# Who adds up attention's weights: the running sums move from POOL's loop to VectorE's step

## Chip, cores and metric

One Trainium2 chip, all 8 cores, one program on each. The metric is the device time of the slowest core in microseconds. Four cores share a sequence; each core works on 256 query tokens of its own and on all 1024 tokens of its sequence as keys.

## What is computed

A macaron block on x (2 sequences, 1024 tokens, 512 wide): half of a mixture-of-experts feed-forward, attention with 16 heads of 32, and the feed-forward again. Attention is what matters here; it is written as a scan over 8 blocks of 128 keys:

```python
for k_j, v_j in blocks:                       # 8 blocks of 128 keys
    s = q @ k_j.T * scale
    m_ij = max(s)                             # maximum of each query in this block
    p = exp(s - m_ij); l_ij = sum(p)
    m_new = maximum(m, m_ij)
    beta = exp(m_ij - m_new); alpha = exp(m - m_new)
    l_new = alpha * l + beta * l_ij           # running sum of weights
    out = alpha * l / l_new * out + beta * l_ij / l_new * (p @ v_j)
```

The kernel uses final maxima: with `beta_j = exp(m_j - m_final)` and the weight `w_j = beta_j * l_j` of a block, the output is the sum over j of `w_j * (p_j @ v_j)` divided by the sum over j of `w_j`. These two sums over the 8 blocks are what the change is about.

## The kernel before, in words

Each engine runs a program of its own, in the order in which it is written; semaphores tie them together. First comes the feed-forward over 1024 tokens (about 45 to 205 us of the profile), then the keys, queries and values, then attention's steps (about 274 to 386 us), the output projection, and the feed-forward for the core's own 256 tokens.

Attention has 4 groups of 4 heads, and 8 steps in each: `STEPS` is 32, step = 8 * g + kt, one step for each block of keys. For step s:

- TensorE (L1930 on) runs `attend(s - 1)` (L1891, matmuls at L1902: weighted values and sums of weights, 16 matmuls of 256 columns), the units of the step, and `scores(s + 1)` (L1914). `attend(s)` waits until the bank used two steps before was drained (`block_drained`).
- ScalarE (L1064 on) takes the exponentials (L1069) and its part of the units.
- VectorE (L1541 on) takes the first maximum of the step, then `weigh(s - 1)`, then in two places `invert` or `output` of the group before, then the other units, then a split of weights in some steps (`STEP_SPLITS`).

Here "the weigh of step s" is the one that runs in step s, so `weigh(s - 1)`. The units of a step (`step_units`, L169 on) prepare the next groups. A "max" unit is one matmul of scores (L1874) and one reduction of its bank to block maxima (L1466); 2, 2, 3, 3, 3 and 3 of them stand in the first six steps of groups 0 to 2. A "K" unit (12 matmuls, L1592; high part on ScalarE, L1012; low part on VectorE, L1450) stands in steps 1 and 4 of groups 0 and 1. "beta" units (8 transposes in four units, L1882, copied by ScalarE at L1035) stand in the first step of groups 1 to 3, and "maxT" units (L1887, cast by VectorE at L1475) in the seventh step of groups 0 to 2. Units take the PSUM banks 0 and 7 in turn, and each waits until the one before it in its bank was drained. After the last maximum of a group VectorE runs `negate` (L1486 to L1493). Group 3 has no maxima.

`weigh` (L1497) multiplies the sums of weights and the weighted values of one block by beta: L1509 and L1511. In the first block of a group the products go straight into `weight_total` and `weighted`, in the others into `block_weight` and `term`, two buffers each. From there POOL adds them: its loop stands at L819 to L832, two additions for each of the 28 other steps, L828 and L831. The profile names buffers by the memory that they reuse: `weight_total` and `weighted` read as `x_sb`, `block_weight` as `bias`. `invert` (L1514, reciprocal at L1516) and `output` (L1518, L1522 to L1524) finish a group in steps 1 and 2 of the next; both wait for the sums. After its loop POOL waits for the stores of the second feed-forward (`rows_stored(1)`), which come after attention.

## Time and profile before

| | us |
|---|---|
| median of 3 runs | 491.58 (490.85 to 492.38) |
| the profiled execution, its own time | 493.1 |
| its span on the slowest core (core 2) | 491.3 |
| spans of the other cores | 484.5 to 489.9 |

The span is the time from the first to the last instruction of the slowest core; 1.8 us lie around it. The granted clock of TensorE is 0.919 of full speed over the span on core 2, and 0.922 to 0.933 on the others. In the rows below PE is TensorE, PEld its weight loads, DVE VectorE, ACT ScalarE, POOL GpSimd. A timeline row has the start, the time taken, the engine, the line, the operation with its tiles, and in square brackets the idle time of the engine before it and what ended it. A count of x3 merges three instructions that follow one another. All rows are of core 2 unless they say otherwise.

### The profile page before, as it was taken

Reading aid. Unit: us, or ns where it says so; the run is one execution under the profiler, and the core shown is the slowest. Engines: PE = TensorE matmul, PEld = TensorE weight load, DVE = VectorE, ACT = ScalarE, POOL = GpSimd, SP = SyncE. Lnnn points to the kernel's source line nnn. Section 1 sums busy time; section 2 is a strip of 40 time slices with the busy share of each in tenths; the row PEclk is TensorE's granted clock in tenths of the full one; section 3 lists DMA queues with packets and bytes.
Section 4 is the critical chain, followed back from the end, with each engine's and each line's share of the span. In section 5 each row is a group of like instructions: output and inputs, shape, how many; then the busy total and the mean of one; then the engine's idle time right before and its main releaser. Section 6 shows DMA issues by size and latency. Waiting matters only on the chain.

```text
span 491.3 us, 7959 instructions; the slowest of 8 cores (484.5 to 491.3 us)
## 1 busy us (share of the span) xinstructions
PE 402.2 (82%) x2892; PEld 316.0 (64%) x2892; DVE 328.0 (67%) x711; ACT 219.4 (45%) x350; POOL 136.7 (28%) x137
## 2 busy tenths in 40 slices
PE   4826999999989992666899998887979777878984
PEld 4524788888888891564787755554545666767872
DVE  3885775665564542699264376977877646998777
ACT  1633554445445434134314426236366026765750
POOL 0005153254243202114010034232355303363310
PEclk9776999999999998579799999999599987997999
DMA  7973564665574222847246222146202012899632
GB/s 212 326 204 79 205 189 162 204 209 191 170 256 149 72 65 100 257 138 134 65 107 183 53 67 62 46 140 183 109 21 88 33 43 65 222 288 297 237 125 84
DMA packets 23490, 71.72 MB, mean 146 GB/s; under 512 B 4958, under 2 KB 7646, under 8 KB 20880
## 3 DMA queue, kind: packets, MB, share of 16 engines
q1 hardware_dynamic: 19232, 59.43, 39.7%
q0 software_dynamic: 4208, 11.66, 8.2%
q8 instruction: 27, 0.44, 0.4%
q14 instruction: 23, 0.19, 0.1%
HBM read 54.17 MB, written 9.44 MB: 129 GB/s over the span
## 4 chain that ended last, share of the span: by engine, by line
PE 50%; DVE 23%; DMA 11%; issue 6%; ACT 6%; POOL 2%; SPq 0%; DVEq 0%; POOLq 0%; ACTq 0%
PE ps L1592 28%; DMA rows<-h_rows,token_row 4%; PE ps L1902 4%; DVE gu_lo L1105 3%; PE ps L1874 3%; PE ps L1731 3%; DMA gu_raw<-w_gu 3%; DMA pair<-y_rows 2%; DVE x_sb L1412 2%; PE ps L1683 2%; DVE block_max L1466 2%; PE ps L1603 2%; DMA x_sb<-x 2%; DVE stats L1131 2%; ACT gu_hi L846 1%
## 5 line engine op out<-in xcount | busy, mean ns | idle before, releaser
L1105 DVE TENSOR_TENSOR gu_lo<-gu_raw,gu_hi 128x704 fp32r<-128x704 f32 (+1 forms) x69 | 68.3, 1024 | 18.0 <-ACT gu_hi L846 17.8
L724 POOL DMA_INDIRECT rows<-h_rows,token_row x31 | 41.0, 1321 | 78.4 <-DVE result_row L1242 61.2
L846 ACT ACTIVATE gu_hi<-gu_raw 128x704 fp32r<-128x704 f32 (+1 forms) x80 | 56.3, 753 | 6.2 <-issue 3.2
L1466 DVE TENSOR_REDUCE block_max<-ps 128x4 f32<-128x512 f32 x64 | 41.9, 687 | 23.1 <-PE ps L1874 22.6
L734 POOL DMA_INDIRECT y_rows<-y_sb,result_row x22 | 23.4, 1062 | 115.0 <-ACT y_sb L929 108.6
L929 ACT ACTIVATE y_sb<-ps 128x512 f32<-128x512 f32 (+1 forms) x32 | 16.6, 517 | 71.8 <-PE ps L1592 52.5
L828 POOL TENSOR_TENSOR x_sb<-x_sb,bias 128x256 f32<-128x256 f32 x28 | 20.6, 734 | 95.1 <-DVE bias L1509 94.0
L1069 ACT ACTIVATE pair<-ps 128x1024 f32<-128x1024 f32 x32 | 32.6, 1022 | 28.8 <-PE ps L1914 28.6
L1592 PE MATMUL ps<-gu_hi,rowsT_hi 128*128 128x352 f32 x192 | 43.9, 351 | 0.9 <-issue 0.9
L1592 PE MATMUL ps<-gu_hi,rowsT_lo 128*128 128x352 f32 x192 | 39.1, 326 | 0.0
L1592 PE MATMUL ps<-gu_lo,rowsT_hi 128*128 128x352 f32 x192 | 39.0, 325 | 0.0
L1609 PE MATMUL ps<-const 128*128 128x128 f32 x112 | 20.5, 367 | 19.3 <-DVE x_sb L1414 12.2
L1310 DVE TENSOR_TENSOR rowsT_lo<-ps,rowsT_hi 128x512 fp32r<-128x512 f32 x24 | 16.5, 689 | 28.4 <-ACT rowsT_hi L899 28.4
L1609 PEld LDWEIGHTS ps<-const 128*128 128x128 f32 x112 | 20.0, 279 | 19.8 <-DVE x_sb L1414 12.6
L1592 PEld LDWEIGHTS ps<-gu_hi,rowsT_lo 128*128 128x128 f32 x192 | 32.6, 191 | 0.0
L1592 PEld LDWEIGHTS ps<-gu_lo,rowsT_hi 128*128 128x128 f32 x192 | 32.6, 191 | 0.0
L1874 PE MATMUL ps<-kst,qst 96*128 96x512 f32 x64 | 27.6, 475 | 5.7 <-DVE block_max L1466 4.0
L1592 PEld LDWEIGHTS ps<-gu_hi,rowsT_hi 128*128 128x128 f32 x192 | 31.0, 195 | 1.9 <-issue 1.3
L1124 DVE TENSOR_TENSOR dn_lo<-dn_raw,dn_hi 128x768 fp32r<-128x768 f32 x32 | 29.7, 951 | 0.0
L1592 PE MATMUL ps<-dn_hi,actsT_hi 128*128 128x512 f32 x72 | 22.4, 419 | 6.7 <-DVE actsT_lo L1334 6.7
L855 ACT ACTIVATE dn_hi<-dn_raw 128x768 fp32r<-128x768 f32 x32 | 26.0, 841 | 3.3 <-DMA dn_raw<-w_dn 3.3
L1683 PE MATMUL ps<-const,rows 128*128 128x128 f32 (+1 forms) x124 | 19.2, 281 | 7.7 <-DMA rows<-h_rows,token_row 3.9
(177 smaller groups left out, 822.8 us busy)
## 6 DMA issues: line engine op xcount, KB each, us to landing
gu_raw<-w_gu SPq DMA_DIRECT2D x16, 1408.0 KB
dn_raw<-w_dn SPq DMA_DIRECT2D x16, 768.0 KB, 7.5
pair<-y_rows SPq DMA_DIRECT2D x10, 512.0 KB, 4.5
gu_raw<-w_attn SPq DMA_DIRECT2D x4, 1024.0 KB
kst<-kT_hi SPq DMA_DIRECT2D x62, 64.0 KB, 2.0
x_sb<-x SPq DMA_DIRECT2D x4, 512.0 KB, 8.3
kst<-kT_lo SPq DMA_DIRECT2D x31, 64.0 KB, 2.0
h_rows<-h_sb SPq DMA_DIRECT2D x6, 256.0 KB, 7.7
```

Of the source, the lines that this page charges most:

```text
L724: nc.gpsimd.indirect_dma_start(out=rows[0:rows_of_block, slot, :], out_offset=None, in_=h_rows, in_offset=bass.IndirectOffsetOnAxis(ap=tok ...
L734: nc.gpsimd.indirect_dma_start(out=y_rows, out_offset=bass.IndirectOffsetOnAxis(ap=result_row[:, e, k:k + 1], axis=0), in_=y_sb[:, slot, : ...
L846: nc.scalar.activation(gu_hi[:, j % 2, cols], gu_raw[place][:, cols], ACT.Copy).then_inc(gu_hi_done, 1)
L855: nc.scalar.activation(dn_hi[:, j % 2, cols], dn_raw[:, j % 2, cols], ACT.Copy).then_inc(dn_hi_done, 1)
L1069: nc.scalar.activation(probsT[:, step % 2, :, :].rearrange("p h q -> p (h q)"), ps[:, banks, :].rearrange("p b q -> p (b q)"), ACT.Exp, sc ...
L1105: v.tensor_tensor(gu_lo[:, j % 2, cols], gu_raw[raw_place(j)[0]][:, cols], gu_hi[:, j % 2, cols].bitcast(F32), ALU.subtract).then_inc(gu_l ...
L1124: v.tensor_tensor(dn_lo[:, j % 2, cols], dn_raw[:, j % 2, cols], dn_hi[:, j % 2, cols].bitcast(F32), ALU.subtract).then_inc(dn_lo_done, 1)
L1466: v.tensor_reduce(block_max[:, q, half * HALF_BLOCKS:(half + 1) * HALF_BLOCKS, h], bank.rearrange("p (j k) -> p j k", k=P), AX.X, ALU.max) ...
L1592: mm = pe.matmul(to, lhs(c, a), rhs(c, b), start=n == 0, stop=n == len(parts) - 1)
L1609: pe.matmul(ps[:, WARM_BANK, 0:P], ident, ident, start=True, stop=True)
L1683: mm = pe.transpose(ps[:, ROWS_BANK, c * many:(c + 1) * many], rows[0:many, slot, c * P:(c + 1) * P], ident[0:many, 0:many])
L1874: mm = pe.matmul(bank, qst[0:STACK, g * HG + h, q * P:(q + 1) * P], kst[0:STACK, g % 2, h, half * BANK:(half + 1) * BANK], start=True, sto ...
```

## The change

POOL's loop is dropped. VectorE gets a function `add_up(step)` with the same two additions, the same semaphores, and no wait for the products themselves except `block_drained` between the two additions. It is called with the step before, behind the last unit of each step and ahead of the split of weights, and once more after the last weigh.

```diff
@@ POOL @@
             pool.wait_ge(bias_added, 1)
-            for step in range(STEPS):
-                g, kt = divmod(step, TT)
-                if kt:
-
-                    done = g * (TT - 1) + kt - 1
-                    pool.wait_ge(weight_ready, step + 1)
-                    if done:
-                        pool.wait_ge(totals_added, done)
-                        pool.wait_ge(terms_added, done)
-                    nc.gpsimd.tensor_tensor(weight_total[:, g % 2, :], weight_total[:, g % 2, :], block_weight[:, step % 2, :],
-                                            ALU.add).then_inc(totals_added, 1)
-                    pool.wait_ge(block_drained, step + 1)
-                    nc.gpsimd.tensor_tensor(weighted[:, g % 2, :], weighted[:, g % 2, :], term[:, step % 2, :],
-                                            ALU.add).then_inc(terms_added, 1)
             rows_stored(1)
@@ VectorE @@
+            def add_up(step):
+
+                g, kt = divmod(step, TT)
+                if kt:
+                    done = g * (TT - 1) + kt - 1
+                    if done:
+                        dve.wait_ge(totals_added, done)
+                        dve.wait_ge(terms_added, done)
+                    v.tensor_tensor(weight_total[:, g % 2, :], weight_total[:, g % 2, :], block_weight[:, step % 2, :],
+                                    ALU.add).then_inc(totals_added, 1)
+                    dve.wait_ge(block_drained, step + 1)
+                    v.tensor_tensor(weighted[:, g % 2, :], weighted[:, g % 2, :], term[:, step % 2, :],
+                                    ALU.add).then_inc(terms_added, 1)
+
@@
                 for u in step_units[step]:
                     if u not in first:
                         unit(u)
+                if step:
+                    add_up(step - 1)
                 if step in STEP_SPLITS:
                     split_gu(*STEP_SPLITS[step])
             weigh(STEPS - 1)
+            add_up(STEPS - 1)
             invert(GROUPS - 1)
```

VectorE's order from the end of step 1 to the weigh of step 3, before (L1509 and L1511 are a weigh, L1466 a maximum):

```order
L1466 TENSOR_REDUCE block_max<-ps 128x4 x2
L1509 TENSOR_TENSOR bias<-ps,x_sb 128x256
L1511 TENSOR_TENSOR term<-ps,bias 128x256
L1466 TENSOR_REDUCE block_max<-ps 128x4 x3
L1509 TENSOR_TENSOR bias<-ps,x_sb 128x256
```

And now, where the lines are 14 lower up to the weigh (L1495 and L1497 the weigh, L1452 a maximum) and L1508 and L1511 are the two additions:

```order
L1452 TENSOR_REDUCE block_max<-ps 128x4 x2
L1495 TENSOR_TENSOR bias<-ps,x_sb 128x256
L1497 TENSOR_TENSOR term<-ps,bias 128x256
L1452 TENSOR_REDUCE block_max<-ps 128x4 x2
L1508 TENSOR_TENSOR x_sb<-x_sb,bias 128x256
L1511 TENSOR_TENSOR x_sb<-x_sb,term 128x256
L1452 TENSOR_REDUCE block_max<-ps 128x4
L1495 TENSOR_TENSOR bias<-ps,x_sb 128x256
```

A pair of additions now stands behind the last maximum of step 2 and ahead of the first of step 3, and so on.

VectorE's order from the casts of maxT in step 14 to the first maximum and the weigh of step 16, before (L1105 is a split of weights):

```order
L1475 CAST qst<-ps 16x4x128 x2
L1105 TENSOR_TENSOR gu_lo<-gu_raw,gu_hi 128x512
L1509 TENSOR_TENSOR bias<-ps,x_sb 128x256
L1511 TENSOR_TENSOR term<-ps,bias 128x256
L1105 TENSOR_TENSOR gu_lo<-gu_raw,gu_hi 128x512
L1466 TENSOR_REDUCE block_max<-ps 128x4
```

And now:

```order
L1461 CAST qst<-ps 16x4x128 x2
L1508 TENSOR_TENSOR x_sb<-x_sb,bias 128x256
L1511 TENSOR_TENSOR x_sb<-x_sb,term 128x256
L1091 TENSOR_TENSOR gu_lo<-gu_raw,gu_hi 128x512
L1495 TENSOR_TENSOR bias<-ps,x_sb 128x256
L1497 TENSOR_TENSOR term<-ps,bias 128x256
L1508 TENSOR_TENSOR x_sb<-x_sb,bias 128x256
L1511 TENSOR_TENSOR x_sb<-x_sb,term 128x256
L1091 TENSOR_TENSOR gu_lo<-gu_raw,gu_hi 128x512
L1452 TENSOR_REDUCE block_max<-ps 128x4
```

Each split of weights stands behind a pair of additions; the third pair of this place is behind `negate`, ahead of the weigh of step 14. No other engine's order changes but POOL's, which loses its 56 additions.

## Rows read from the trace of the kernel before

**Rows 1.** Page, part 1: busy us (share of span) x instructions of each engine.
```profile
PE 402.2 (82%) x2892; PEld 316.0 (64%) x2892; DVE 328.0 (67%) x711; ACT 219.4 (45%) x350; POOL 136.7 (28%) x137
```

**Rows 2.** Busy time by engine, attention's steps 0 to 23; last: clock, DMA share, GB/s.
```profile
276.00:369.00 93.00, 79.88 (x662) 49.26 (x654) 69.84 (x138) 42.35 (x54) 31.32 (x42) 0.94 0.29 85
```

**Rows 3.** Groups by line, 276 to 369 us: count | busy, mean ns | idle before.
```profile
L1466 DVE TENSOR_REDUCE block_max<-ps 128x4 f32<-128x512 f32 x47 | 31.3, 687 | 10.9 <-PE ps L1874 10.4
```

**Rows 4.** Timeline of VectorE, steps 3 to 6: start us, us taken, [idle before].
```profile
285.48 0.41 DVE L1509 TENSOR_TENSOR bias<-ps,x_sb 128x256 f32<-128x256 f32 x1
...
286.27 2.01 DVE L1466 TENSOR_REDUCE block_max<-ps 128x4 f32<-128x512 f32 x3
...
291.40 0.69 DVE L1450 TENSOR_TENSOR kT_lo<-ps,kT_hi 128x512 fp32r<-128x512 f32 x1 [2.33 <-ACT kT_hi L1012]
...
294.10 0.69 DVE L1466 TENSOR_REDUCE block_max<-ps 128x4 f32<-128x512 f32 x1 [0.74 <-PE ps L1874]
...
298.58 1.36 DVE L1475 CAST qst<-ps 16x512 fp32r<-16x512 f32 x2
```

**Rows 5.** Timeline of TensorE: the K unit of step 4, the scores of step 8.
```profile
287.61 1.21 PE L1592 MATMUL ps<-hT_hi,gu_hi 128*128 128x512 f32 x4
...
300.15 0.74 PE L1914 MATMUL ps<-qst,kst 112*128 112x256 f32 x4
```

**Rows 6.** Timeline of VectorE: output's operations in step 10 and after step 31.
```profile
313.80 0.72 DVE L1522 TENSOR_TENSOR x_sb<-x_sb,inv 128x256 f32<-128x256 f32 x1
...
315.28 0.42 DVE L1524 TENSOR_TENSOR outT_lo<-x_sb,outT_hi 128x256 fp32r<-128x256 f32 x1
315.62 1.97 DVE L1466 TENSOR_REDUCE block_max<-ps 128x4 f32<-128x512 f32 x3
...
386.21 0.42 DVE L1522 TENSOR_TENSOR x_sb<-x_sb,inv 128x256 f32<-128x256 f32 x1
386.67 0.29 DVE L1523 CAST outT_hi<-x_sb 128x256 fp32r<-128x256 f32 x1
```

**Rows 7.** Timeline of VectorE, steps 14 to 16.
```profile
329.71 0.42 DVE L1509 TENSOR_TENSOR bias<-ps,x_sb 128x256 f32<-128x256 f32 x1
...
330.62 1.36 DVE L1475 CAST qst<-ps 16x512 fp32r<-16x512 f32 x2
332.38 0.69 DVE L1105 TENSOR_TENSOR gu_lo<-gu_raw,gu_hi 128x512 fp32r<-128x512 f32 x1 [0.41 <-ACT gu_hi L846]
...
333.81 0.96 DVE L1105 TENSOR_TENSOR gu_lo<-gu_raw,gu_hi 128x512 fp32r<-128x512 f32 x1
334.85 0.69 DVE L1466 TENSOR_REDUCE block_max<-ps 128x4 f32<-128x512 f32 x1
```

**Rows 8.** Timeline of TensorE: where it waits in steps 18 and 24.
```profile
343.87 0.79 PE L1874 MATMUL ps<-kst,qst 96*128 96x512 f32 x1 [1.82 <-DVE block_max L1466]
...
366.67 0.66 PE L1882 MATMUL ps<-const,h_sb 128*128 128x128 f32 x4 [0.85 <-ACT x_sb L1035]
```

**Rows 9.** Last group: POOL's last add of weights; VectorE's first weigh, last reciprocal.
```profile
383.65 0.74 POOL L828 TENSOR_TENSOR x_sb<-x_sb,bias 128x256 f32<-128x256 f32 x1 [0.17 <-POOL x_sb L831]
...
369.31 0.43 DVE L1509 TENSOR_TENSOR x_sb<-ps,x_sb 128x256 f32<-128x256 f32 x1 [2.93 <-PE ps L1902]
...
384.43 1.75 DVE L1516 RECIPROCAL inv<-x_sb 128x256 f32<-128x256 f32 x1 [1.46 <-POOL x_sb L828]
```

**Rows 10.** Busy time and clock of core 2, 344 to 349 us (columns of rows 2).
```profile
344.00:349.00 5.00, 5.00 (x25) 2.83 (x26) 4.56 (x9) 1.54 (x2) 1.60 (x2) 0.50 0.06 23
```

**Rows 11.** Timeline of VectorE, the weighs of steps 18 and 19, core 2.
```profile
344.33 0.41 DVE L1509 TENSOR_TENSOR bias<-ps,x_sb 128x256 f32<-128x256 f32 x1
...
349.18 0.41 DVE L1509 TENSOR_TENSOR bias<-ps,x_sb 128x256 f32<-128x256 f32 x1
```

**Rows 12.** The same two weighs on core 3.
```profile
344.70 0.41 DVE L1509 TENSOR_TENSOR bias<-ps,x_sb 128x256 f32<-128x256 f32 x1
...
347.88 0.41 DVE L1509 TENSOR_TENSOR bias<-ps,x_sb 128x256 f32<-128x256 f32 x1
```

## The prediction

> **What bounds the kernel now.** First the page: over the whole span TensorE is busy 82%, VectorE 67% and POOL 28% [rows 1], which says little of the stage that is touched. So next the busy time of that stage, steps 0 to 23 of attention. Of its 93.0 us TensorE has matmuls in flight for 79.9, VectorE is busy 69.8 and POOL 31.3, at a clock of 0.94 [rows 2]. VectorE is idle 23 us there. Then the groups by line: the 47 reductions to block maxima are VectorE's largest item, 687 ns each, and of their 10.9 us of idle time 10.4 end with the very matmul that makes their input [rows 3]. The two engines hand banks to each other, and neither is the bound throughout. Then the timeline tells who waits where. In steps 2 and 3 VectorE runs without a gap [rows 4], and TensorE starts the K unit at 287.61 [rows 5], when the last maximum of step 3 has left its bank: the three reductions from 286.27 start 0.61 to 0.67 apart, so the second ends at about 287.55, and the third belongs to step 4. Then VectorE waits 2.33 us for K's high part, and 0.74 us for the next maximum [rows 4]. So a VectorE instruction costs its full time in some steps and nothing in others. In the last group there are no maxima: there VectorE's last reciprocal waits 1.46 us for POOL [rows 9].
>
> **The price of one add.** The trace has no such add on VectorE. The nearest row has the same form, two SBUF operands of 128x256 in float32: output's subtraction takes 0.42 us, and the next instruction starts 0.34 us after it [rows 6]. An add that waits for nothing late should do the same, so a pair is 0.68 us. The waits added are for semaphores that VectorE itself raised long before, except `block_drained`, which the weigh ahead raised at least one add earlier; I cost them at nothing. Below, each add can't be had under 0.29, the cast of equal size with POOL silent, a pair 0.58; above, 0.46, the spacing of two operations where the second waits for the first (386.21 to 386.67), a pair 0.92 [rows 6]. I take 0.68, since the form is the same.
> The Trainium skill (VectorE: DVE Perf Modes, The DRAIN you can't avoid) says that the next operation doesn't start until the pipe of the one before is empty, which speaks against this change: by it a pair would cost its two full lengths. The trace's 0.34 behind a 0.42 us subtraction doesn't agree for this form; by the rule the sum below would be 1.9 us higher.
>
> **What comes back.** POOL's 28 pairs go. While they run, operations of VectorE that read SBUF alone are longer. Output's three operations take 313.80 to 315.62, 1.82 us, in step 10, and with POOL silent 0.46 to the cast, 0.29 and a start gap of about 0.04, and 0.34: 1.13 us [rows 6]. So 0.69 comes back in each of groups 1 and 2. A split of weights took 0.96 in step 15 and 0.69 in step 14 [rows 7]: 0.27 comes back.
>
> **The sum, step by step.** A pair is issued behind the maxima of its step, so the question each time is who next waits for VectorE.
> 1. Group 0. Step 2's pair stands in an unbroken run that ends with the bank for K: +0.68. Step 3's is behind the last bank that K needs, and goes into the 2.33 us; step 4's goes into the 0.74 [rows 4]. Step 5's stands between the negated maxima and the weigh of step 6, whose casts began at 298.58 and ended at 299.94 [rows 4]; the scores of step 8 wait for them and began at 300.15 [rows 5], so 0.21 hides and +0.47 shows. The pairs of steps 6 to 8 have idle time of VectorE in front of the next maximum.
> 2. Group 1. Step 10's pair is paid for by the 0.69 from output: 0. Steps 11 and 12 are as 3 and 4: 0. Steps 13, 14 and 15 have casts, two splits and no pause. Starting at 329.71 [rows 7]: pair 0.68, weigh and gap 0.91, two casts 1.28 (1.36 less 0.08 of overlap), pair 0.68, split 0.61 (0.69 less 0.08), weigh 0.79 (285.48 to 286.27 in [rows 4]), pair 0.68, split 0.61 give 335.95 for the first maximum of step 16, which now starts at 334.85: +1.10. The beta transposes wait for its bank.
> 3. Group 2 has no K unit to hide behind. Step 16's pair, less pauses of some 0.2, is in front of step 17's reciprocal of 1.74, behind which TensorE already waits 1.82 us [rows 8]: +0.50. Step 18's is paid for by output. Step 19's fits, on this core, into the pause that its slower TensorE leaves [rows 10]; elsewhere it would show. Step 20's is as step 2's: +0.68. Steps 21 to 23 are as 13 to 15, with wider splits: +1.10, which shows where TensorE waits for the copies of beta at 366.67 [rows 8]; those need the weigh of step 24.
> 4. Group 3. VectorE's work from 369.31 [rows 9] is eight weighs (8 x 0.79), seven pairs (7 x 0.68), a reciprocal 1.78, output 1.13 and a split 0.81, 14.8 us, ending at 384.2 where POOL now lets the reciprocal start at 384.43 [rows 9]. POOL's pace of about 1.6 us a step (two adds of 0.74 and a wait of 0.17, less overlap) becomes VectorE's of 1.47, but VectorE has more to do than POOL had: -0.2.
> Together 0.68 + 0.47 + 1.10 + 0.50 + 0.68 + 1.10 - 0.2 = **+4.3 us**; 12 of the 28 pairs are exposed, two of them repaid. Nothing else moves: no DMA is issued elsewhere, POOL's and SP's queues meet their next waits at the same events, and what follows attention shifts as a whole. The profiled execution took 493.1, 1.5 above the median of the runs, so it goes to 497.4, and the median from 491.58 to **495.9**. With a pair at 0.58 the sum is 4.3 - 12 x 0.10 = 3.1, at 0.92 it is 4.3 + 12 x 0.24 = 7.2: 494.7 to 498.8.
>
> **Rivals.**
> A. TensorE's clock. It waited 1.82 us before 343.87 [rows 8], and from 344 to 349 the granted clock was 0.50, that is 1.2 GHz [rows 10]. From the weigh of step 18 to that of step 19 took 4.85 us there [rows 11], on core 3 3.18 us [rows 12]: 1.7 us for one such stretch. The added pairs lengthen such waits. Two more stretches on the slowest core give 4.3 + 3.4 = 7.7, 499.3. Against it: in rows of most steps TensorE's waits stay well under a microsecond. The Trainium skill (TensorE: Matmul & The Clock Gate, What's actually happening) says that activity releases the throttle and idleness brings it back; the fall behind this wait agrees.
> B. Faster. VectorE's idle 23 us [rows 2] exceed the 14.3 us of the 21 pairs in steps 0 to 23. Mechanism: in steps 2, 5, 13 to 16 and 20 to 23 TensorE, not VectorE, turns out to set the pace, so all pairs go into pauses, and what stays is 2 x 0.69 from output, 0.27 and about as much again at a split of step 23, and 0.2 in group 3: -2.1, 489.5. It decides from the point where less than 2.1 us of pairs show; the sum above has 6.4 (4.3 and the 2.1). Against it stand the unbroken runs [rows 4, 7]. By the Trainium skill (GPSIMD Engine Reference, Engine selection) an elementwise add on a tile belongs on VectorE, GpSimd being about twice as slow; the rows have 0.34 against 0.74, but that helps only where POOL is waited for, once [rows 9].
> C. A third of those 6.4 us shows, 2.1, because TensorE has slack that the rows don't show, and what comes back pays for it: 0, 491.6, no difference.
> D. Every pair is paid, because a bank or a weigh is always late: 14.3 - 2.1 = +12.2, 503.8.
> That the change doesn't do what it says is excluded by the order of VectorE's instructions.
>
> **Chances.** Forecast 0.62, A 0.14, B 0.10, C 0.09, D 0.05. A measurement of this kernel can tell some 0.3% (1.5 us) from no change. Slower are the forecast, A and D: 0.81; same C: 0.09; faster B: 0.10. The range leaves out B, D and part of C: from 492.8, 1.2 above the median, to 499.8, which takes in A and the upper bound of a pair.
>
> **What would show it.** Right: adds of 0.42 on VectorE, 0.34 apart, 56 of them; VectorE busy some 14 us more in steps 0 to 23 and attention (first weigh to last reciprocal) 4 us longer; K's unit of step 4 and the first maximum of step 16 later by 0.7 and by 1.1 beyond what came before; output back at 1.13; the last reciprocal waiting for no one. Wrong: attention no longer than now, or a pair spaced over 0.9, or the step from 18 to 19 at half clock on most cores.

## The result and the profile after

The changed kernel takes 497.17 us in the median of 17 runs (494.30 to 505.26), the kernel before 493.17 on the same chips (17 runs, the three of the prediction among them). The ratio is **1.0079, 95% interval 1.0051 to 1.0108**, that is 3.9 us slower (2.5 to 5.3); the forecast was 4.3. The ratios leave executions disturbed in their clock out; the profiled one of e4_deferred is itself such a one, but the four cores concerned have lost their time ahead of attention, and in attention they differ no more than the others.

The page of the profiled execution (495.8 us, span 494.0, core 2 again the slowest), its part 1:
```profile
PE 399.4 (81%) x2892; PEld 312.7 (63%) x2892; DVE 338.5 (69%) x767; ACT 219.3 (44%) x350; POOL 94.5 (19%) x81
```
Against [rows 1] VectorE has 56 instructions more and 10.5 us more to do, POOL 56 fewer and 42.2 us less. The busy time of steps 0 to 23 on core 2 (from 1.8 us before the first weigh to the weigh of step 25, as the window of [rows 2] stood to its kernel; columns as there), and the groups by line in it:
```profile
272.50:370.00 97.50, 80.68 (x663) 48.58 (x655) 80.95 (x180) 43.18 (x54) 0.00 (x0) 0.95 0.27 80
```
```profile
L1452 DVE TENSOR_REDUCE block_max<-ps 128x4 f32<-128x512 f32 x47 | 31.3, 687 | 6.0 <-PE ps L1877 5.5
L1508 DVE TENSOR_TENSOR x_sb<-x_sb,bias 128x256 f32<-128x256 f32 x21 | 8.8, 418 | 0.1
L1511 DVE TENSOR_TENSOR x_sb<-x_sb,term 128x256 f32<-128x256 f32 x21 | 8.8, 419 | 0.0
```
The same 47 maxima, each 687 ns as before, but the idle time in front of them that ended with their matmul fell from 10.4 us [rows 3] to 5.5: about 4.9 us of the adds went in there. The stretch itself is 97.5 us instead of 93.0.

The timeline of VectorE (start us, us taken, [idle before]), at the places of [rows 4], [rows 6] and [rows 7]:
```profile
279.69 0.42 DVE L1497 TENSOR_TENSOR term<-ps,bias 128x256 f32<-128x256 f32 x1
280.03 1.28 DVE L1452 TENSOR_REDUCE block_max<-ps 128x4 f32<-128x512 f32 x2
281.23 0.42 DVE L1508 TENSOR_TENSOR x_sb<-x_sb,bias 128x256 f32<-128x256 f32 x1
281.56 0.42 DVE L1511 TENSOR_TENSOR x_sb<-x_sb,term 128x256 f32<-128x256 f32 x1
281.89 0.69 DVE L1452 TENSOR_REDUCE block_max<-ps 128x4 f32<-128x512 f32 x1
...
288.41 0.69 DVE L1436 TENSOR_TENSOR kT_lo<-ps,kT_hi 128x512 fp32r<-128x512 f32 x1 [1.78 <-ACT kT_hi L998]
...
311.23 0.41 DVE L1522 TENSOR_TENSOR x_sb<-x_sb,inv 128x256 f32<-128x256 f32 x1
...
312.35 1.29 DVE L1452 TENSOR_REDUCE block_max<-ps 128x4 f32<-128x512 f32 x2
...
327.69 0.42 DVE L1495 TENSOR_TENSOR bias<-ps,x_sb 128x256 f32<-128x256 f32 x1
...
333.25 0.69 DVE L1452 TENSOR_REDUCE block_max<-ps 128x4 f32<-128x512 f32 x1
...
384.74 1.75 DVE L1516 RECIPROCAL inv<-x_sb 128x256 f32<-128x256 f32 x1
```
The two adds of a pair start 0.33 us apart and the next maximum 0.33 behind: 0.66 to 0.67 a pair. Output takes 1.12 us (311.23 to 312.35) instead of 1.82. From the weigh that begins at 327.69 to the first maximum of step 16 are 5.56 us; before they were 329.71 to 334.85, 5.14, and the step before had grown as well. The last reciprocal has no wait in front of it.

TensorE's waits, where they changed (the K unit of step 4, the wait behind output of group 0, the beta unit that needs the bank of step 16's first maximum, the wait behind the reciprocal of group 1, and the beta units of step 24); the first line is the wait behind output of group 0 in the kernel before, the others are of the change:
```profile
316.37 1.10 PE L1874 MATMUL ps<-kst,qst 96*128 96x512 f32 x2 [1.72 <-DVE block_max L1466]
```
```profile
284.62 1.20 PE L1595 MATMUL ps<-hT_hi,gu_hi 128*128 128x512 f32 x4
...
313.09 1.10 PE L1877 MATMUL ps<-kst,qst 96*128 96x512 f32 x2 [1.02 <-DVE block_max L1452]
...
333.99 0.66 PE L1885 MATMUL ps<-const,h_sb 128*128 128x128 f32 x4 [1.43 <-DVE block_max L1452]
...
342.69 0.50 PE L1877 MATMUL ps<-kst,qst 96*128 96x512 f32 x1 [2.27 <-DVE block_max L1452]
...
363.37 1.09 PE L1885 MATMUL ps<-const,h_sb 128*128 128x128 f32 x8
366.40 0.65 PE L1885 MATMUL ps<-const,h_sb 128*128 128x128 f32 x4 [1.93 <-ACT x_sb L1021]
```
The last wait has grown from 0.85 [rows 8] to 1.93. ScalarE's row at the same place shows for whom: `x_sb<-ps` at 365.75 had itself waited 1.83 us for `bias`, the weigh of step 24, which stood behind two pairs and two splits. Behind the waits of 2.27 and of 1.93 us the clock falls (to 0.73 and 0.62 in the mean of the stretches shown):
```profile
342.00:346.00 4.00, 3.27 (x23) 1.64 (x23) 3.90 (x9) 1.54 (x2) 0.00 (x0) 0.73 0.02 4
367.00:370.00 3.00, 3.00 (x26) 1.45 (x24) 0.00 (x0) 2.12 (x3) 0.00 (x0) 0.62 0.00 0
```

**Attention as the yardstick.** The whole time carries noise of the stages behind attention, so the experiments are read from attention's own length, first weigh to last reciprocal, and its four groups of eight steps. These are differences of start times of the weigh's first instruction in the timeline of each core. Intervals that no half-clock stretch touches agree within some 0.03 us over all cores and all kernels that share the code, so 0.1 us can be read.

| kernel | group 0 | group 1 | group 2 | group 3 | attention, mean of 8 cores | lowest |
|---|---|---|---|---|---|---|
| before | 30.24 | 32.48 | 27.14 | 15.11 | 106.19 | 104.97 |
| after | 31.20 | 33.87 | 30.1 to 30.8 | 14.73 | 110.70 | 109.93 |
| e1_no_adds | 30.23 | 31.77 | 26.12 | 11.99 | 100.72 | 100.12 |
| e2_covered | 30.23 | 32.47 | 27.14 | 14.04 | 104.51 | 103.87 |
| e3_exposed | 31.20 | 33.86 | 30.3 to 30.8 | 14.04 | 109.87 | 109.42 |
| e4_deferred | 30.22 | 32.70 | 28.85 | 14.96 | 107.84 | 106.73 |
| e5_pool_waits | 30.23 | 32.48 | 27.14 | 14.05 | 104.95 | 103.88 |
| e6_last_half | 30.23 | 32.48 | 27.14 | 13.98 | 104.42 | 103.80 |
| e7_warm24 | 31.21 | 33.88 | 30.4 to 32.9 | 14.73 | 111.18 | 110.23 |
| e8_early_invert | 30.22 | 32.49 | 26.0 to 27.2 | 13.10 | 103.59 | 102.47 |
| e9_warm24_short | 31.20 | 33.86 | 29.43 | 14.73 | 109.79 | 109.20 |
| e10_early_half | 30.22 | 32.47 | 25.9 to 27.1 | 13.01 | 103.55 | 102.37 |
| e11_early_deferred | 30.25 | 33.33 | 27.18 | 13.95 | 104.88 | 104.70 |
| e12_half_warm | 30.24 | 33.83 | 27.2 to 28.0 | 13.01 | 105.91 | 104.34 |

Groups in us on the cores without a half-clock stretch there; a range where every core has one, except that 29.43 of e9_warm24_short is the length on six cores whose one stretch, behind step 18, costs nothing. The mean holds the stretches: 1.2 us of them before (106.19 less 104.97).

### The profile page after: what moved, and what is told of

Read it like the earlier page. It is cut to its first block, busy times and chain, and to the rows that moved or that the text cites. A ratio compares the mean times of both kernels' runs of the same rounds, so it can differ in the third digit from the quotient of the medians.

```text
span 494.0 us, 7958 instructions; the slowest of 8 cores (487.4 to 494.0 us)
## 1 busy us (share of the span) xinstructions
PE 399.4 (81%) x2892; PEld 312.7 (63%) x2892; DVE 338.5 (69%) x767; ACT 219.3 (44%) x350; POOL 94.5 (19%) x81
## 4 chain that ended last, share of the span: by engine, by line
PE 49%; DVE 25%; DMA 11%; issue 7%; ACT 5%; POOL 2%; SPq 0%; DVEq 0%; ACTq 0%; POOLq 0%
PE ps L1595 30%; DVE gu_lo L1091 5%; DMA gu_raw<-w_gu 3%; DMA rows<-h_rows,token_row 3%; DVE block_max L1452 3%; PE ps L1734 3%; PE ps L1905 3%; PE ps L1877 2%; DMA pair<-y_rows 2%; PE ps L1686 2%; DVE bias L1495 2%; PE ps L1606 1%; DMA x_sb<-x 1%; DVE x_sb L1511 1%; POOL gu_lo L790 1%
## 5 line engine op out<-in xcount | busy, mean ns | idle before, releaser
L724 POOL DMA_INDIRECT rows<-h_rows,token_row x31 | 39.8, 1284 | 218.4 <-DVE result_row L1228 200.5
L1091 DVE TENSOR_TENSOR gu_lo<-gu_raw,gu_hi 128x704 fp32r<-128x704 f32 (+1 forms) x69 | 64.5, 968 | 20.0 <-ACT gu_hi L832 19.8
L1452 DVE TENSOR_REDUCE block_max<-ps 128x4 f32<-128x512 f32 x64 | 41.9, 687 | 18.2 <-PE ps L1877 17.7
L1612 PE MATMUL ps<-const 128*128 128x128 f32 x112 | 18.6, 343 | 17.6 <-DVE x_sb L1400 11.4
L1612 PEld LDWEIGHTS ps<-const 128*128 128x128 f32 x112 | 18.0, 255 | 18.2 <-DVE x_sb L1400 11.8
L1877 PEld LDWEIGHTS ps<-kst,qst 96*128 96x128 f32 x64 | 12.2, 196 | 19.6 <-DVE block_max L1452 14.3
```

Source lines behind the costliest of these rows:

```text
L724: nc.gpsimd.indirect_dma_start(out=rows[0:rows_of_block, slot, :], out_offset=None, in_=h_rows, in_offset=bass.IndirectOffsetOnAxis(ap=tok ...
L1091: v.tensor_tensor(gu_lo[:, j % 2, cols], gu_raw[raw_place(j)[0]][:, cols], gu_hi[:, j % 2, cols].bitcast(F32), ALU.subtract).then_inc(gu_l ...
L1452: v.tensor_reduce(block_max[:, q, half * HALF_BLOCKS:(half + 1) * HALF_BLOCKS, h], bank.rearrange("p (j k) -> p j k", k=P), AX.X, ALU.max) ...
L1612: pe.matmul(ps[:, WARM_BANK, 0:P], ident, ident, start=True, stop=True)
L1877: mm = pe.matmul(bank, qst[0:STACK, g * HG + h, q * P:(q + 1) * P], kst[0:STACK, g % 2, h, half * BANK:(half + 1) * BANK], start=True, sto ...
```

## The experiments

All are edits of the kernel before, unless said otherwise. "The pair of step s" is the one that the change issues in step s of the loop, as in the prediction.

**1. All adds left out, and POOL silent** (e1_no_adds). It leaves out the 28 pairs and their waits, so the sums hold one block instead of eight, and the routing behind attention gets other data: its second feed-forward, and so its whole time (693.6), says nothing. Attention up to the last reciprocal can be read.
```diff
-            for step in range(STEPS):
...
-                    nc.gpsimd.tensor_tensor(weight_total[:, g % 2, :], weight_total[:, g % 2, :], block_weight[:, step % 2, :],
...
-                dve.wait_ge(totals_added, (g + 1) * (TT - 1))
...
-                dve.wait_ge(terms_added, (g + 1) * (TT - 1))
```


> Leaves out all 56 additions of the running sums, on POOL and on VectorE, and the waits for them; the output is then of the last products only. It measures what POOL's additions cost while they run beside the others. Theory (pairs cost only where VectorE is waited for; POOL's additions lengthen VectorE's operations that read SBUF alone): output's three operations at 1.13 instead of 1.82 us, so 0.69 in each of groups 1 and 2, splits 0.3 to 0.6, and in group 3 the end of TensorE's steps lets the last reciprocal go some 1.5 to 2 us earlier: the time 3 to 4.5 us under before. Rival (contention is worth nothing): only group 3's share, -1.5 to -2. Rival (the half-clock stretches are what moves): attention differs from before by whole stretches of about 1.7 us, and without them not at all.

POOL's adds cost what comes back here: 0.71 in group 1 (32.48 to 31.77; the interval with output went from 4.51 to 3.79), 0.7 in group 2's output (on core 1, the only one without a half-clock stretch there) and 0.3 at a split (the interval of step 23, 1.91 to 1.60), and 3.12 in group 3, where 1.5 to 2 were expected. The change put back, over this kernel and away from the half-clock stretches, 0.97, 2.10, 3.3 (29.43 less 26.12) and 2.74 us, 9.1 of the 18.8 that 28 pairs of 0.67 take. In group 3 VectorE is not busy throughout without the adds. Its timeline there:
```profile
367.37 0.42 DVE L1490 TENSOR_TENSOR bias<-ps,x_sb 128x256 f32<-128x256 f32 x1 [0.59 <-PE ps L1881]
...
369.04 0.42 DVE L1490 TENSOR_TENSOR bias<-ps,x_sb 128x256 f32<-128x256 f32 x1 [0.79 <-PE ps L1881]
...
371.02 1.74 DVE L1496 RECIPROCAL inv<-x_sb 128x256 f32<-128x256 f32 x1
```

**2. The 21 pairs of steps 2 to 24, split by the prediction's own division.** Two kernels keep POOL's loop and give VectorE only some of the pairs: e2_covered those of steps 3, 4, 6, 7, 8, 11, 12 and 24, which the prediction costs at nothing; e3_exposed the other 13. In both, POOL's two adds wait for their own sum only; that turned out to be an edit of its own (experiment 4).
```diff
+    TOTALS_BY_DVE = {2, 3, 5, 6, 7, 10, 11, 23}
+    TERMS_BY_DVE = {2, 3, 5, 6, 7, 10, 11, 23}
...
+                    if step not in TOTALS_BY_DVE:
...
+                for s in AT_END.get(step, ()):
+                    add_up(s)
```


> VectorE does 8 of the 28 pairs, those that the prediction called covered: at the ends of steps 3, 4, 6, 7, 8, 11, 12 and 24; POOL does the other 20. Theory: no change, -0.3 to +0.5 us, the first weighs of groups 1 to 3 at the same distance from each other as before on cores without a half-clock stretch. Rival (every pair is paid): 8 x 0.67 = +5.4 us.

> The other 13 pairs of steps 0 to 24 on VectorE, those called exposed or repaid (ends of steps 2, 5, 10, 13 to 16 and 18 to 23); POOL does the other 8 of these groups and all of group 3. Theory: as much as the whole change or a little more, +4 to +5.5 us over before, with the step 23 to 24 interval at 5.1 us instead of 3.8. Rival (cost goes by VectorE's busy time, wherever the pair stands): 13/28 of the change, about +1.9. Rival (every pair is paid): +8.7.

Groups 0 to 2 of e2_covered are those of before within 0.02 us; its ratio is 0.9999 (0.9952 to 1.0045). Eight pairs, 5.4 us of added work for VectorE, cost nothing. Groups 0 and 1 of e3_exposed are those of the change within the same; group 2 has the change's intervals too, but for the half-clock stretches, and the long interval of step 24 (4.7 to 5.1 us) with them. Its ratio is 1.0092 (1.0045 to 1.0140). So what the change costs lies in these 13 pairs and nowhere else. The intervals give each its price, on cores without a half-clock stretch there:

| place | forecast | after less before |
|---|---|---|
| pair of step 2, behind the K bank | 0.68 | 0.55 |
| step 5, casts before the scores of step 8 | 0.47 | 0.43 |
| step 10 with output | 0 | -0.11 |
| steps 13 to 15 | 1.10 | 1.09 |
| step 16, in front of the reciprocal | 0.50 | 0.44 |
| step 18 with output | 0 | -0.13 |
| step 19 | 0 on core 2, else 0.68 | 0.67 |
| step 20 | 0.68 | 0.67 |
| steps 21 to 23 | 1.10 | 1.08 |
| group 3 | -0.2 | -0.38 |

Their sum is 4.31 (4.24 by the lowest lengths, 109.20 of e9_warm24_short less 104.97).

**3. The same 28 pairs on VectorE, later** (e4_deferred). Where a pair stood in front of something waited for, it goes behind it: those of steps 2 and 10 to the end of steps 3 and 11, those of 5, 13 and 21 behind the casts of the step after, those of 7, 15 and 23 behind the next weigh.
```diff
+            for end, some in ((2, ()), (3, (1, 2)), (5, ()), (6, (4, 5)), (7, ()), (10, ()), (11, (9, 10)), (13, ()), (14, (12, 13)),
+                               (15, ()), (21, ()), (22, (20, 21)), (23, ())):
+                AT_END[end] = some
+            AFTER_WEIGH = {8: (6,), 16: (14,), 24: (22,)}
```


> All 28 pairs on VectorE as in the change, but moved to where it waits: the pairs of steps 2 and 10 one step later, behind the last maximum of steps 3 and 11; those of steps 5, 13 and 21 behind the casts of the next step; those of steps 7, 15 and 23 behind the weigh of the next. Theory: 2.5 to 4 us under the change, so 0 to +1.5 over before: 0.5 each from steps 2 and 10, 0.45 from step 5, 0.67 each from steps 15 and 23, and no half-clock stretch in step 24 (1.3). Rival (cost goes by VectorE's busy time): the same as the change, +3.9.

Group 0 is back to 30.22, so all of its 0.96 us was the place of two pairs and none of it the work. Group 1 keeps 0.22 of its 1.39. Group 2 keeps most of its cost: 1.71 of 2.29 where no half-clock stretch adds to it (28.85 and 29.43, less 27.14). In step 22 most cores now have such a stretch (the interval is 5.0 to 5.7 us on six, 4.45 on two). In the mean attention is 2.9 us under the change, as expected, and 1.65 over the kernel before, a little more than the 1.5 expected. Ratio 1.0047 (0.9997 to 1.0097): between the two kernels, and the whole time alone could not tell it from either.

**4. POOL's waits in the kernel before** (e5_pool_waits), since group 3 of experiment 2 came out at 14.04 where only POOL's waits had changed there.
```diff
                     if done:
                         pool.wait_ge(totals_added, done)
-                        pool.wait_ge(terms_added, done)
```
with the second wait placed in front of the second add.


> All additions on POOL as before; only POOL's waits differ: the addition of weights waits for the last addition of weights, and that of values for the last of values, instead of the first waiting for both. The loop of the two kernels that split the pairs between the engines had this form too. Theory: POOL's wait of 0.17 us a step for its own last result goes, so group 3 (weigh of step 25 to the last reciprocal) takes 14.0 us instead of 15.1, as it did in both of them, everything else as before: -1.0 us. Rival: the 1.1 us in those two came from the pair of step 24 being VectorE's; then 15.1 here and no change.

Group 3 is 14.05 on every core against 15.11: POOL's first add had waited each time for the end of its own second one, the 0.17 us of [rows 9], which it needs not. Now its adds follow each other at 0.69 us without a gap:
```profile
373.69 0.74 POOL L836 TENSOR_TENSOR x_sb<-x_sb,term 128x256 f32<-128x256 f32 x1
374.38 0.74 POOL L830 TENSOR_TENSOR x_sb<-x_sb,bias 128x256 f32<-128x256 f32 x1
```
The ratio, 1.0007 (0.9973 to 1.0040), doesn't show 1.06 us. So POOL's pace in the last group was a bound of the kernel before by its waits as much as by its adds. The change's gain of 0.38 there is smaller than that of this line.

**5. The last group divided** (e6_last_half): experiment 4, and in group 3 VectorE adds the weights and POOL the values.


> As the last, but in group 3 VectorE adds the weights and POOL the values. Theory: VectorE's work from the weigh of step 25 to the last reciprocal is 8 x 0.79 + 7 x 0.34 + 1.78 + 1.13 + 0.81 = 12.4 us, against 14.7 with whole pairs and 15.1 with POOL's pairs; TensorE's own pace there allows 12.0 (the run without additions). So 12.4 to 13.2 us and the time -2 to -2.7. Rival (VectorE's addition, which reads SBUF twice, and POOL's block each other in every step): above 14, -1 or less.

13.98 us, where 12.4 to 13.2 were expected: a miss, and only 0.07 under experiment 4. Its timeline in that group tells why:
```profile
368.36 0.84 POOL L836 TENSOR_TENSOR x_sb<-x_sb,term 128x256 f32<-128x256 f32 x1 [5.30 <-DVE term L1519]
368.65 0.71 DVE L1548 CAST outT_hi<-x_sb 128x256 fp32r<-128x256 f32 x1
...
371.02 0.84 POOL L836 TENSOR_TENSOR x_sb<-x_sb,term 128x256 f32<-128x256 f32 x1 [1.82 <-DVE term L1519]
371.09 0.64 PE L1932 MATMUL ps<-pair,v_sb 128*32 128x256 f32 x8 [0.66 <-DVE term L1519]
371.19 1.43 DVE L1110 TENSOR_TENSOR gu_lo<-gu_raw,gu_hi 128x704 fp32r<-128x704 f32 x1
...
373.55 0.64 PE L1932 MATMUL ps<-pair,v_sb 128*32 128x256 f32 x8 [0.73 <-DVE term L1519]
```
While POOL adds, the cast takes 0.71 and the split 1.43; with POOL silent they take 0.29 [rows 6] and 0.89 (L1091 in the change). POOL is no longer waited for, but VectorE is slowed at the group's start and TensorE waits for its `term`. Ratio 0.9962 (0.9930 to 0.9995).

**6. The clock in step 24.** Is the interval of step 24, 4.8 to 5.1 us on six cores against 3.80 before, the late beta itself or the clock behind it? Filler matmuls, which write to a bank that nobody reads, go into TensorE's wait of the changed kernel, behind the second unit of beta:
```diff
                     if u not in last:
                         unit(u)
+                    if u == ("beta", GROUPS - 1, 1):
+                        warm_up()
```


> The change, with 14 matmuls of a constant added on TensorE in step 24, ahead of the beta unit that waits 1.9 us there; their result is not used. Theory: the interval between the weighs of steps 24 and 25, 4.8 to 5.1 us on six of eight cores after the change and 3.8 before, is TensorE at half clock after that wait; kept busy it stays at full clock and the interval is 3.8 to 4.0 on all, the time 0.7 to 1.2 us under the change, so +2.8 to +3.2 over before. Rival (the interval is a wait for VectorE or ScalarE): it stays at 4.8 to 5.1, and so does the time.

The 28 instructions took 3.29 us, more than the wait of 1.93. TensorE came late to the next unit of beta, and the interval stayed at 4.77 on six cores (6.3 on two) although the stretch was gone: the size was wrong, and the run decides nothing. (Its ratio, 1.0175 from 1.0130, is more than attention's 111.18 against 110.70 explains; that stays open.) With half of them:
```diff
+                        for n in range(7):
+                            pe.matmul(ps[:, WARM_BANK, 0:P], ident, ident, start=True, stop=True)
```


> The changed kernel with 7 filler matmuls (14 instructions of 0.1175 us, some 1.65 us) in TensorE's wait of 1.93 us in step 24, half of what the run before had, so that they end before ScalarE's copies of beta do. Theory (the wait costs time only through the clock): the interval from the weigh of step 24 to that of step 25 is 3.8 to 4.0 us on all cores instead of 4.8 to 5.1 on six, the half-clock stretch near 365 is gone, attention is about 0.8 us shorter in the mean (109.9 against 110.7). Rival (the late beta itself costs it, not the clock): the stretch goes and the interval stays over 4.5.

Timelines of TensorE and ScalarE, and the clock there:
```profile
363.11 1.73 PE L1945 MATMUL ps<-const 128*128 128x128 f32 x14
...
364.56 1.08 ACT L1021 ACTIVATE x_sb<-ps 128x512 f32<-128x512 f32 x2 [1.84 <-DVE bias L1495]
...
365.21 0.66 PE L1885 MATMUL ps<-const,h_sb 128*128 128x128 f32 x4 [0.37 <-ACT x_sb L1021]
```
```profile
366.00:370.00 4.00, 4.00 (x47) 2.44 (x46) 2.12 (x3) 3.03 (x4) 0.00 (x0) 1.00 0.00 0
```
ScalarE waits for the weigh as long as in the changed kernel (1.84 against 1.83), beta is as late as there, and the interval is 3.80 us on seven cores. On core 6, where a half-clock stretch had ended in step 23, TensorE itself was late, the wait to fill was gone and the filler was waited for: 4.66. So the delay of beta costs nothing in that interval, and the fall of the clock behind it all of the 1.0 to 1.3 us. Attention is 0.91 us shorter, 109.79 against 110.70. The ratio, 1.0106 (1.0028 to 1.0184), is too wide to show it.

**7. The reciprocal one step earlier** (e8_early_invert): experiment 4, and the reciprocals of groups 0 to 2 right behind the weigh of their group's last step, instead of behind the next.
```diff
-                if step > TT and step % TT == 1:
+                if step and step % TT == 0:
                     invert(step // TT - 1)
```


> As e5_pool_waits, all additions on POOL, and the reciprocal of a finished group is taken in the first step of the next, behind the weigh and ahead of the maxima, where VectorE has 2.2 to 3 us without work, instead of in the second step. Theory: the wait of 1.8 us of TensorE behind the reciprocal in step 18 goes, group 2 takes 25.5 to 26.5 us instead of 27.1, less where the half-clock stretch at 342 us goes with it; in group 3 VectorE has 1.8 us less to do, 12.5 to 13.5 us. Time -3 to -4.5. Rival: the reciprocal now waits for POOL's last addition and delays the second maximum of the first step, and the gain is under 1.5.

The intervals in which the reciprocal stood went from 3.77 to 2.13 (from the weigh of step 17) and from 2.58 to 1.61 (from that of step 25), and group 3 to 13.10. Part is given back at once: in step 19 TensorE waits 1.72 us for a bank, the clock falls on all cores, and the interval 3.18 becomes 3.6 to 4.7. In the mean attention gains 2.6 us, where a time shorter by 3 to 4.5 was expected. Ratio to before 0.9962 (0.9939 to 0.9986): faster than both kernels.

**8. Both** (e10_early_half: experiments 5 and 7).


> POOL keeps the sums of steps 0 to 24; in group 3 VectorE adds the weights and POOL the values; the reciprocal of groups 0 to 2 stands right behind the weigh of the group's last step. Theory (gains of the two edits add up where they touch different places): groups 1 and 2 as in the run with the early reciprocal alone (weigh of step 16 to 17 about 2.1, 24 to 25 about 1.6), group 3 13.0 us, since the two single edits gave 13.10 and 13.98 against 15.11 and the early reciprocal already took out what blocked the group's start; attention 103 to 104. Rival (both edits free the same time, POOL's turn at the end): group 3 no shorter than 13.1 and the time equal to that of the early reciprocal alone, ratio 0.996.

Group 3 is 13.01, as the theory had it: from experiment 4, which both edits contain, the early reciprocal takes 0.95 us off the group (14.05 to 13.10), the division 0.07 (to 13.98), and both 1.04. They add up, but the division had next to nothing to give, so the whole time is that of the early reciprocal alone, which the rival expected. Ratio 0.9966 (0.9935 to 0.9997).

**9. All pairs on VectorE, later, and the early reciprocal** (e11_early_deferred). The pairs of steps 8, 16 and 24 stand behind the weigh too, since the reciprocal needs them.
```diff
+            AFTER_WEIGH = {8: (6, 7), 16: (14, 15), 24: (22, 23)}
+            AT_END[8] = AT_END[16] = AT_END[24] = ()
```


> All 28 pairs on VectorE, in the later places of the run with the moved pairs, those of steps 7, 15 and 23 right behind the weigh, and the reciprocal of groups 0 to 2 right behind them. Theory (the early reciprocal helps by letting VectorE's 1.7 us overlap TensorE's beta work, whoever adds): from the weigh of step 16 to that of step 17 and of 24 to 25 together 1.5 to 2.5 us less than in the run with the moved pairs, attention 105 to 106.5 on most cores, ratio 0.995 to 1.002. Rival (with POOL gone VectorE has no slack there, so the reciprocal and the pair ahead of it delay the maxima and the clock falls): those two intervals shrink, the ones next to them grow by as much, attention 107 to 109, ratio 1.003 to 1.010.

The intervals in which the reciprocal stood (the expectation calls them those of steps 16 and 24; they begin at the weighs of steps 17 and 25) are 1.98 and 1.56, together 2.8 us less than with the moved pairs alone (3.77 and 2.58). Not all is gain: that of step 9, where the reciprocal of group 0 stood, is 0.46 longer, and those of steps 16 and 24, where reciprocal and pairs stand now, are 0.18 and 0.11 longer. Seven of eight cores have no half-clock stretch between the first weigh and the last reciprocal. Their attention is 104.7, 0.27 under the lowest length of before, and the mean 104.88 is 1.3 under that of before and 5.8 under that of the change. TensorE's waits on core 0 around the place where the change has 2.27 us:
```profile
331.60 0.66 PE L1917 MATMUL ps<-const,h_sb 128*128 128x128 f32 x4 [0.83 <-DVE block_max L1471]
...
338.69 0.50 PE L1909 MATMUL ps<-kst,qst 96*128 96x512 f32 x1 [0.65 <-DVE block_max L1471]
...
341.80 1.10 PE L1909 MATMUL ps<-kst,qst 96*128 96x512 f32 x2 [0.90 <-DVE block_max L1471]
```
None of these is over 0.90. Ratio 0.9972 (0.9937 to 1.0008), against the change's 1.0079: the same adds on the same engine, and the loss is gone. That it beats the kernel before is not shown. Nor do the places of the adds alone do it: the early reciprocal helps POOL's kernel as well. Like for like, with the early reciprocal in both, attention is 1.3 us longer with the adds on VectorE (104.88) than on POOL (103.59 in experiment 7); the ratios, 0.9972 and 0.9962, are too wide to tell the two apart.

**10. Fillers for experiment 8** (e12_half_warm), to take the stretches near 310 and 343 us out.
```diff
                     attend(step - 1)
+                for n in range(6 if step in (TT + 2, 2 * TT + 2) else 0):
+                    pe.matmul(ps[:, WARM_BANK, 0:P], ident, ident, start=True, stop=True)
```


> The kernel of the previous call with the early reciprocal and the divided last group, and 6 filler matmuls (12 instructions of 0.1175 us, 1.41 us) behind the attend of step 10 and of step 18, where TensorE waited 1.72 us for a bank while VectorE did output. Theory (that wait costs time only through the clock): the half-clock stretches near 310 and 343 are gone on all cores, the intervals of steps 18 to 19 and of steps 10 to 12 are 3.2 and 9.2 us on every core, attention 101.2 to 101.6 us everywhere, that is 2.1 less in the mean than without the filler, ratio to the kernel before 0.990 to 0.994. Rival (the fall has another cause, or the filler is in the way of the matmuls behind it): the interval of step 18 stays over 4 us and the ratio is 0.996 or more.

The timeline of core 3:
```profile
335.56 1.60 PE L1968 MATMUL ps<-const 128*128 128x128 f32 x12
336.92 0.72 PE L1904 MATMUL ps<-kst,qst 96*128 96x512 f32 x2
...
341.41 0.50 PE L1904 MATMUL ps<-kst,qst 96*128 96x512 f32 x1 [1.72 <-DVE block_max L1471]
```
```profile
337.44 0.69 DVE L1471 TENSOR_REDUCE block_max<-ps 128x4 f32<-128x512 f32 x1 [1.40 <-PE ps L1904]
```
The fillers stand one step too early: TensorE, which runs ahead, meets its wait of 1.72 us in step 19, not in 18. In step 18 it was waited for, and VectorE lost 1.40 us there (1.35 in each of the two intervals). The stretches stayed. Ratio 0.9987 (0.9953 to 1.0020). It says nothing on the theory, since the wait was never filled, although it came out as the rival had it (the filler in the way); whether fillers in steps 11 and 19 would bring this version below 0.996 was not tried.

## Why the prediction was right, and where it missed

- **The price of a pair**, 0.68: measured 0.66 to 0.67, taken from a subtraction of the same form. Both bounds, 0.58 and 0.92, were unneeded. The adds of 0.42 us follow each other at 0.33. The Trainium skill (VectorE: DVE Perf Modes, The DRAIN you can't avoid) has the next operation start when the pipe is empty, and one that is not held start earlier; the prediction named only the first, and the 28 pairs agree with the second.
- **Which pairs show.** The division into pairs that are hidden and pairs that are not is the step on which the forecast rests, and experiment 2 confirms it: eight at nothing, the whole cost in the rest.
- **Their sizes.** Steps 13 to 15, 20 and 21 to 23 came within 0.02 us. The pair of step 2 was over-sized by 0.13. Between the last row of VectorE's run and TensorE's K unit the prediction took the bank as the only bound, but the profile after has the unit start 10.32 us behind the first weigh where it was 9.8, half a microsecond later and not 0.7. Steps 10 and 18 give 0.11 and 0.13 more than nothing, step 16 0.06 and group 3 0.18, of which 0.1 is a slip in the sum: 369.31 and 14.8 make 384.1 and not 384.2. So on a core without half-clock stretches the forecast was 4.3 + 0.68 for step 19 = 5.0, and 4.3 was measured.
- **Core 2.** There the forecast hid the pair of step 19 in the slow interval, and so it came: 4.42 before, 4.05 after. Core 2's attention went from 106.61 to 110.44, +3.83: its half-clock stretches cost 1.6 before (106.61 less 104.97) and 1.2 after (110.44 less 109.20), and 4.24 less 0.4 is 3.8. The forecast's 4.3 is half a microsecond over it, by the sizes of the point above. The whole time, +3.9, proves less than its nearness to 4.3 suggests: its interval goes from 2.5 to 5.3. In the mean over the cores attention grew by 4.5 (110.70 less 106.19), because terms that were 0.7 too large together and a clock that was priced at nothing offset each other, and that is luck.
- **Group 3.** POOL's pace of 1.59 us a step became VectorE's 1.46, as worked out, and the last reciprocal waits for no one. That 1.06 us of POOL's pace were a matter of its waits was in [rows 9] (0.17 in front of an add, releaser POOL itself) and was read only as a duration.
- **"VectorE busy some 14 us more"** missed: 11.1 more (80.95 less 69.84). What comes back with POOL silent belongs in this term too: 2 x 0.7 at output, 0.6 over seven splits, 0.3 over six casts. These make 14.0 less 2.3 = 11.7; the last 0.6 stays open.
- **"Nothing else moves"** is the step that failed. The forecast priced the clock at no change, with more half-clock stretches as rival A. They moved. The stretch of step 10 to 11, on four cores before, is left on core 6 alone: output is 0.7 us shorter with POOL silent, and TensorE's wait behind it fell from 1.72 to 1.0 us on all cores. Step 24 has a new one on six cores, at 1.0 to 1.3 us. The one behind step 18, on four cores before, is on all eight. On six of them it costs nothing more: the interval behind it is 3.85 us with it, and 3.85 in e11_early_deferred without, since VectorE sets it. On cores 2 and 7, where it lasts some 6.8 us, that interval is 4.05 and 3.99. In the mean over the cores stretches cost 1.2 us before and 1.5 after (110.70 less 109.20). The wait in front of the new one was foreseeable, and with it the risk: the prediction names TensorE's 0.85 us wait for beta [rows 8] and lets 1.10 us show in front of it, which makes 1.95; 1.93 was measured, and [rows 8, 10] have a fall at 1.82. The Trainium skill (TensorE: Matmul & The Clock Gate, What's actually happening) has idleness bring the throttle back, and the filled wait of experiment 6 agrees.
- **Rivals.** B and C needed TensorE to set the pace in steps 2, 5, 13 to 16 and 20 to 23; each of these places showed. D fell with experiment 2. A priced 3.4 us more of stretches; they came to 0.3 more in the mean, and to 0.4 less on core 2.

The mechanism, then: the adds are cheaper on VectorE than on POOL by more than half, and cost time where they stand in front of a bank, a cast or a weigh that TensorE waits for. Experiment 2 shows this, and experiment 3 moves them and 2.9 us of the cost go. How the 5.8 us between the change and e11_early_deferred divide was measured in two steps: 2.9 with the places of the pairs (110.70 to 107.84), 3.0 with the reciprocal and the three pairs ahead of it (107.84 to 104.88). By the lowest lengths, which hold no stretch that costs time (the change's is that of e9_warm24_short), the steps are 2.5 (109.20 to 106.73) and 2.0 (to 104.70), so 1.3 of the 5.8 us are clock. So other places for the pairs alone leave 1.8 us of 4.2 (106.73 less 104.97), mostly in group 2; the rest of the recovery came with the earlier reciprocal, which POOL's kernel can have too.

## What to carry to other kernels

An instruction that moves to a busy engine should be priced by what stands behind it there: of 28 equal pairs some cost 0.67 us and some nothing, and the share of busy time (67%) told neither. When the engine that feeds TensorE gets more to do, add the new delay to each TensorE wait that is already there. Where the sum comes near a wait behind which the trace shows a fall of the clock, price that too, and try another place in the order before giving the move up; if that takes a second edit, give it to the kernel before as well and compare the two. And look at what the slow engine's own waits are for: one `wait_ge` in POOL's loop, moved behind the add that doesn't need it, was worth 1.06 us in a group, and moving POOL's work 0.38.

## What was not expected of the hardware

- POOL's adds slow VectorE by kind of operation: the cast 0.29 to 0.71 us, output's multiplication 0.42 to 0.72, a 128x704 split 0.89 to 1.43, while the weigh (one operand in PSUM) stays at 0.42 and the maxima at 0.687. POOL's add was slowed in turn, 0.73 alone and 0.84 to 0.93, in a few places 1.17 and 1.38, beside VectorE. The Trainium skill (GPSIMD Engine Reference, Key points) has the two share their way to SBUF, with contention for operations with two SBUF inputs; for the multiplication and the split the rows agree.
- The clock fell at waits of 1.72 to 2.27 us of TensorE around the reciprocal and output of group 1 (e8, e10, e12 and the change, all cores), and didn't in e11_early_deferred on seven cores, where none there is over 0.90. But the length of the wait doesn't settle it. Near 310 us, with 1.72, five cores of eight had a stretch in e8 and in e10, and three had none. With 1.82 in step 18 four of eight had one there in the kernel before, one in e2_covered and seven in e1_no_adds. On core 4 of e4_deferred the clock stayed at full speed behind 2.25 us, where seven cores had a stretch:
```profile
356.21 0.50 PE L1908 MATMUL ps<-kst,qst 96*128 96x512 f32 x1 [2.25 <-DVE block_max L1471]
```
```profile
356.00:360.00 4.00, 2.78 (x24) 1.53 (x24) 3.90 (x10) 1.54 (x2) 0.00 (x0) 1.00 0.01 2
```
  So a clock term at such a wait is a chance for each core and not a price.
